# Two attention stages of a transformer layer: operand traffic by element, keys apart from queries, and a reordered end

## The diff under test

The features of queries and keys are ordered by element, then by parity of the head and head, where they were ordered by head and then by element; the two weight matrices are permuted on the host to match. The rotary products, the norms, the split into parts and the layout in device memory follow that order. A tile's four stores of parts become one. Loads of keys are apart from loads of queries: for sequence 0 the first four tiles of keys and the first half of the queries are loaded at once after the fourth tile is stored, then each later tile of keys alone, then the second half of the queries. For sequence 1 the first half of the queries is loaded before the keys, the keys in groups of heads over five tiles, then two tiles, then one, and the second half of the queries last; each step waits for what it reads. In the second attention the tiles beside it start every six steps (65, 71, ... 125), and the parts of a tile (transposes, gate, up, down, output projection) have other places among the steps, with the up projection of one tile and the down projection of the last moved past others at the end.

```diff
@@ -33,8 +33,10 @@
 KS = KR + 2
 GJ = H // 2
 RING = 4
-LOADS = 12
-STORES = 5 * 16
+KEYS = 4 * 16
+QUERIES = 8 * 16
+STORES = 2 * 16
+EARLY = 5
 VG = G * DH
 VB = NG * NT * VG
 EPS = 1e-5
...
@@ -381,16 +385,16 @@
             c = Chain(v, d_chain)
             v.wait_ge(qkv_ready, f + 1)
             half = DH // 2
-            qk = bank[:, 0:2 * D].rearrange("p (h r d) -> p h r d", r=2, d=half)
-            sin_part = qk_sin[:, s, :].rearrange("p (h r d) -> p h r d", r=2, d=half)
+            qk = bank[:, 0:2 * D].rearrange("p (q r d h) -> p q r d h", q=2, r=2, d=half)
+            sin_part = qk_sin[:, s, :].rearrange("p (q r d h) -> p q r d h", q=2, r=2, d=half)
 
             def table(k, n):
-                return rope_sb[:, bass.ds(t * 16 + k * half, n)].unsqueeze(1).to_broadcast([P, 2 * H, n])
-
-            v.tensor_tensor(sin_part[:, :, 0, :], qk[:, :, 1, :], table(3, half), ALU.mult).then_inc(d_chain, 1)
-            v.tensor_tensor(sin_part[:, :, 1, :], qk[:, :, 0, :], table(2, half), ALU.mult).then_inc(d_chain, 1)
-            v.tensor_tensor(qk_cos[:, s, :].rearrange("p (h d) -> p h d", d=DH),
-                            bank[:, 0:2 * D].rearrange("p (h d) -> p h d", d=DH), table(0, DH),
+                return rope_sb[:, bass.ds(t * 16 + k * half, n)].unsqueeze(1).unsqueeze(3).to_broadcast([P, 2, n, H])
+
+            v.tensor_tensor(sin_part[:, :, 0], qk[:, :, 1], table(3, half), ALU.mult).then_inc(d_chain, 1)
+            v.tensor_tensor(sin_part[:, :, 1], qk[:, :, 0], table(2, half), ALU.mult).then_inc(d_chain, 1)
+            v.tensor_tensor(qk_cos[:, s, :].rearrange("p (q d h) -> p q d h", q=2, d=DH),
+                            bank[:, 0:2 * D].rearrange("p (q d h) -> p q d h", q=2, d=DH), table(0, DH),
                             ALU.mult).then_inc(d_chain, 1)
             dst = V[:, bass.ds(b * VB, VB)].rearrange("p (g c) -> p g c", g=NG)[:, :, bass.ds(t * VG, VG)]
             v.tensor_copy(dst, bank[:, 2 * D:3 * D].rearrange("p (g c) -> p g c", g=NG)).then_inc(v_copied, 1)
@@ -402,19 +406,20 @@
 
             r = f % RING
...
                             ALU.bitwise_and).then_inc(high_ready, 1)
 
         def d_low(g, f):
             r = f % RING
             g.wait_ge(high_ready, f + 1)
-            g.tensor_tensor(partsT[:, r, 1, :, :], qkT[:, r, :, :], partsT[:, r, 0, :, :], ALU.subtract).then_inc(low_ready, 1)
...
@@ -447,50 +452,53 @@
         def d_store(sp, b, t, i):
             r, cols = i % RING, slice(t * P, (t + 1) * P)
             sp.wait_ge(low_ready, i + 1)
-            for qk in range(2):
-                for k in range(2):
-                    dst = parts_dram[b, qk * H * PR:(qk + 1) * H * PR, cols]
-                    dst = dst.rearrange("(h k d) n -> k h d n", k=2, d=DH)[k]
-                    sp.dma_start(dst, partsT[:, r, k, qk, :]).then_inc(parts_stored[r], 16)
+            sp.dma_start(parts_dram[b, :, cols].rearrange("(c p) n -> p c n", p=P),
+                         partsT[:, r].rearrange("p q k n -> p (q k) n")).then_inc(parts_stored[r], 16)
             sp.dma_start(shift_dram[0, b * H:(b + 1) * H, cols], shiftT[:, r, :]).then_inc(parts_stored[r], 16)
 
         def operands(a, jp, row, count, heads_of, cols):
...
-        def load_operands(sp, b, heads_of, cols, sem):
-
-
-            def rows(qk, jp, r0, count):
-                view = parts_dram[b, qk * H * PR:(qk + 1) * H * PR, cols]
-                return view.rearrange("(g j r) n -> j r g n", j=2, r=PR)[jp, r0:r0 + count, heads_of]
-
+        def rows(b, qk, jp, r0, count, heads_of, cols):
+
+            view = parts_dram[b, qk * H * PR:(qk + 1) * H * PR, cols]
+            return view.rearrange("(r j g) n -> j r g n", j=2, r=PR)[jp, r0:r0 + count, heads_of]
+
+        def load_keys(sp, b, heads_of, cols, sem):
             for jp in range(2):
                 for copy in range(2):
-                    sp.dma_start(operands(Kop, jp, copy * PR, PR, heads_of, cols), rows(1, jp, 0, PR)).then_inc(sem, 16)
-                sp.dma_start(operands(Qop, jp, 0, PR, heads_of, cols), rows(0, jp, 0, PR)).then_inc(sem, 16)
-                sp.dma_start(operands(Qop, jp, PR, DH, heads_of, cols), rows(0, jp, DH, DH)).then_inc(sem, 16)
-                sp.dma_start(operands(Qop, jp, PR + DH, DH, heads_of, cols), rows(0, jp, 0, DH)).then_inc(sem, 16)
-            load_shift(sp, b, heads_of, cols, sem)
+                    sp.dma_start(operands(Kop, jp, copy * PR, PR, heads_of, cols),
+                                 rows(b, 1, jp, 0, PR, heads_of, cols)).then_inc(sem, 16)
+
+        def load_queries(sp, b, cols, sem):
+
+
+            heads_of = slice(0, GJ)
+            for jp in range(2):
+                sp.dma_start(operands(Qop, jp, 0, PR, heads_of, cols),
+                             rows(b, 0, jp, 0, PR, heads_of, cols)).then_inc(sem, 16)
+                sp.dma_start(operands(Qop, jp, PR, DH, heads_of, cols),
+                             rows(b, 0, jp, DH, DH, heads_of, cols)).then_inc(sem, 16)
+                sp.dma_start(operands(Qop, jp, PR + DH, DH, heads_of, cols),
+                             rows(b, 0, jp, 0, DH, heads_of, cols)).then_inc(sem, 16)
+            load_shift(sp, b, cols, sem)
 
         def rows_of(qk):
...
-        START = {17: 65, 18: 71, 19: 77, 20: 83, 21: 89, 22: 96, 23: 102, 24: 108, 25: 114, 26: 119, 27: 124}
-        OUTPUT = MIXED - 2
+        START = {FIRST + UNITS + k: UNITS * NT + 1 + 6 * k for k in range(LAST - F2)}
+
+        TURN_LATE = {UNITS + 2: 19, UNITS + 5: 23}
         misc = ps[3]
 
         def tail_bank(f):
@@ -542,8 +551,17 @@
 
         def outputs(p):
 
-            i = p - OUTPUT
-            return [i] if 0 <= i < 3 * QT else []
+            i = p - (MIXED - 2)
+            return [i] if 0 <= i < 3 else []
+
+        def late_outputs(p):
+
+            i = p - (MIXED - 1)
+            return [i] if 3 <= i < 3 * QT else []
+
+        def turn_step(u):
+
+            return 3 if u in TURN_LATE else 2
 
 
         @block.sync
@@ -566,10 +584,21 @@
                 sp.dma_start(operands(Kop, jp, KR, 2, slice(0, GJ), slice(0, L)),
                              ones_dram.rearrange("(k g) n -> k g n", k=2)).then_inc(ones_loaded, 16)
 
-            for t in range(NT):
+            def stored(i):
+                sp.wait_ge(parts_stored[i % RING], STORES * (i // RING + 1))
+
+            everyone, half = slice(0, GJ), [slice(0, QC), slice(QC, L)]
+            for t in range(QT):
                 d_store(sp, 0, t, t)
-                sp.wait_ge(parts_stored[t % RING], STORES * (t // RING + 1))
-                load_operands(sp, 0, slice(0, GJ), slice(t * P, (t + 1) * P), tile_loaded[t])
+            for t in range(QT):
+                stored(t)
+            load_keys(sp, 0, everyone, half[0], first_loaded[0])
+            load_queries(sp, 0, half[0], first_loaded[0])
+            for t in range(QT, NT):
+                d_store(sp, 0, t, t)
+                stored(t)
+                load_keys(sp, 0, everyone, slice(t * P, (t + 1) * P), keys_loaded[t - QT])
+            load_queries(sp, 0, half[1], second_loaded[0])
 
             def choose(b):
 
...
-                    load_shift(sp, b, slice(0, GJ), slice(0, L), head_loaded[b])
+                    load_shift(sp, b, slice(0, L), head_loaded[b])
 
             choose(0)
             def store(t):
                 d_store(sp, 1, t, NT + t)
 
-            def stored(t):
-                sp.wait_ge(parts_stored[t % RING], STORES * ((NT + t) // RING + 1))
-
-            def load(g, first, last):
-
-                sp.wait_ge(scores_ready, (NG + g + 1) * (2 * NT))
-                load_operands(sp, 1, slice(2 * g, 2 * g + 2), slice(first * P, last * P), group_loaded[g])
-
-            for t in range(5):
+            def used(units):
+
+                sp.wait_ge(scores_ready, units * 2 * NT)
+
+            def keys(first, last, of, to, loaded):
+                load_keys(sp, 1, slice(2 * first, 2 * last), slice(of * P, to * P), loaded)
+
+            for t in range(QT):
                 store(t)
             for t in range(QT):
-                stored(t)
-            for g in range(3):
-                load(g, 0, QT)
+                stored(NT + t)
+            used(QT)
+            load_queries(sp, 1, half[0], first_loaded[1])
+            store(QT)
+            stored(NT + QT)
+            for g in range(NG - 1):
+                used(NG + g + 1)
+                keys(g, g + 1, 0, EARLY, group_keys[g])
                 if g < 2:
-                    store(5 + g)
-            for t in range(QT, NT - 1):
-                stored(t)
-            for g in range(3):
-                load(g, QT, NT - 1)
-            load(3, 0, QT)
+                    store(EARLY + g)
+            stored(NT + EARLY)
+            stored(NT + EARLY + 1)
+            keys(0, NG - 1, EARLY, NT - 1, late_keys)
             store(NT - 1)
-            stored(NT - 1)
-            load_operands(sp, 1, slice(0, GJ), slice((NT - 1) * P, L), last_loaded)
```

(181 more changed lines are left out.)

3 lines of the change are left out of this document (removed).

## The computation

```python
def attn(x, W_q, W_k, W_v, W_o):
    q, k, v = (split_heads(x @ W.T) for W in (W_q, W_k, W_v))     # 16 heads x 8
    q, k = rope(q), rope(k)                                       # pairs (even, odd)
    w = softmax(einsum('blhd,bshd->bhls', q, k) / sqrt(8))
    return merge_heads(einsum('bhls,bshd->blhd', w, v)) @ W_o.T

def fp4_linear(x, w):          # both rounded to FP4 in blocks of 16
    return einsum('bsk,nk->bsn', fp4(x), fp4(w))

def ffn(x):
    return fp4_linear(silu(fp4_linear(x, w_gate)) * fp4_linear(x, w_up), w_down)

x = x + 0.5 * ffn(layernorm(x))
x = x + attn(layernorm(x), W_q, W_k, W_v, W_o)
x = x + 0.5 * ffn(layernorm(x))        # x: (2, 1024, 128), float32
```

## The kernel as it stood

| | |
|---|---|
| time, median of 3 runs | 495.81 us (494.66 to 500.11) |
| the profiled execution | 491.54 us, span 489.4 us |
| PE (TensorE) busy | 396.5 us, 81% |
| DVE (VectorE) busy | 292.0 us, 60% |
| ACT (ScalarE) busy | 282.1 us, 58% |
| granted TensorE clock, mean | 0.888 of full |
| SyncE's queue | 26,119 packets, 15.96 MB |

### Its profile

The page is one execution under the profiler, slowest core; times in us unless marked ns, Lnnn a source line. Parts: engine busy times, 40 slices in busy tenths (PEclk is TensorE's granted clock), DMA queues, the critical chain, the costliest instruction groups (busy, mean ns, idle before and its releaser), DMA issues.

```text
span 489.4 us, 6784 instructions
## 1 busy us (share of the span) xinstructions
PE 396.5 (81%) x2205; PEld 159.9 (33%) x2205; DVE 292.0 (60%) x1015; ACT 282.1 (58%) x388; POOL 73.1 (15%) x170
## 2 busy tenths in 40 slices
PE   0367567678399999999999978989999999986663
PEld 0234233332132333333333323333333333332342
DVE  4899999744226466465474651653556545554695
ACT  1122221145178788888887864867888888673111
POOL 4012333131020211212211200000110000000200
PEclk9976876658589999999999995999999999898776
DMA  6000033323200000002103331000000010000000
GB/s 184 5 1 0 13 83 102 88 79 102 71 23 0 23 17 7 24 8 60 41 28 87 89 100 39 0 1 0 1 2 0 2 43 7 7 5 0 5 7 16
DMA packets 26732, 16.79 MB, mean 34 GB/s; under 512 B 3828, under 2 KB 25204, under 8 KB 26692
## 3 DMA queue, kind: packets, MB, share of 16 engines
q1 hardware_dynamic: 26119, 15.96, 11.7%
q10 hardware_dynamic: 576, 0.39, 0.3%
HBM read 10.76 MB, written 5.57 MB: 33 GB/s over the span
## 4 chain that ended last, share of the span: by engine, by line
PE 51%; DVE 19%; SPq 13%; ACT 7%; issue 4%; DMA 4%; POOL 1%; DVEq 0%; ACTq 0%; POOLq 0%
PE ps L1102 18%; PE ps L1084 13%; ACT prob L964 7%; PE ps L342 4%; SPq L470 4%; PE ps L299 4%; SPq L454 3%; PE ps L296 3%; PE ps L331 2%; PE ps L377 2%; DMA shift_dram<-shiftT 2%; SPq L471 2%; PE ps L1110 2%; DVE bscale L229 2%; SPq L472 1%
## 5 line engine op out<-in xcount | busy, mean ns | idle before, releaser
L964 ACT ACTIVATE prob<-ps 128x1024 f32<-128x1024 f32 x256 | 247.0, 1026 | 86.2 <-PE ps L1084 85.3
L1102 PE MATMUL ps<-prob,Vop 128*32 128x512 f32 x1024 | 144.2, 637 | 0.0
L1084 PE MATMUL ps<-Qop,Kop 34*128 34x512 f32 x512 | 105.9, 475 | 22.8 <-DMA Qop<-shift_dram 14.4
L1084 PEld LDWEIGHTS ps<-Qop,Kop 34*128 34x128 f32 x512 | 43.1, 193 | 145.8 <-ACT prob L964 109.2
L282 POOL TENSOR_TENSOR rstd<-moments,eps 128x1 f32<-128x1 f32 x48 | 9.1, 189 | 206.1 <-DVE moments L514 141.2
L342 PE MATMUL ps<-wdT,hT 128*128 128x128 f32 (+1 forms) x192 | 34.9, 326 | 4.9 <-ACT hT L213 4.9
L348 DVE SCALAR_TENSOR_TENSOR X<-ps,X 128x128 f32<-128x128 f32 x32 | 9.3, 290 | 45.2 <-PE ps L342 44.9
L296 PE MATMUL ps<-wguT,xT 128*128 128x352 f32 x64 | 31.7, 582 | 3.9 <-ACT xT L213 3.8
L310 DVE SCALAR_TENSOR_TENSOR th<-th,ps 128x352 f32<-128x352 f32 x32 | 16.5, 517 | 30.3 <-ACT th L303 30.3
L342 PEld LDWEIGHTS ps<-wdT,hT 128*128 128x128 f32 (+1 forms) x192 | 28.4, 222 | 17.3 <-ACT hT L213 9.2
L1102 PEld LDWEIGHTS ps<-prob,Vop 128*32 128x32 f32 x1024 | 20.5, 110 | 40.6 <-issue 31.6
(11 more groups left out here) (93 smaller groups left out, 464.2 us busy)
## 6 DMA issues: line engine op xcount, KB each, us to landing
parts_dram<-partsT SPq DMA_DIRECT2D x64, 64.0 KB, 2.0
Kop<-parts_dram SPq DMA_DIRECT2D x52, 64.0 KB
Qop<-parts_dram SPq DMA_DIRECT2D x26, 64.0 KB
Qop<-parts_dram SPq DMA_DIRECT2D x52, 32.0 KB
X<-x SPq DMA_DIRECT2D x2, 512.0 KB, 6.1
Kop<-parts_dram SPq DMA_DIRECT2D x16, 48.0 KB
out<-X SPq DMA_DIRECT2D x1, 512.0 KB, 2.6
out<-X SPq DMA_DIRECT2D x8, 64.0 KB, 1.6
```

What stands on the lines that cost most here:

```text
L964: a.activation(prob[:, step % SLOTS, 2 * pr:2 * pr + 2, :], ps[pr][:, :, :], ACT.Exp, scale=SM_SCALE).then_inc(probs_ready, 1)
L1084: last = pe.matmul(ps[pr][:, q, :], Kop[r0:r0 + KS, gj, st * P:(st + 1) * P], Qop[r0:r0 + KS, gj, half * QC:(half + 1) * QC], start=True, ...
L1102: last = pe.matmul(ps[2][32 * j:32 * j + 32, u % 2, :], Vop[u % 2][:, st, j, :], prob[:, step % SLOTS, j, :], start=(st == 0), stop=(st == ...
```

## Measured

The kernel now needs 5.5% less time.

The kernel after takes 470.34 us (median of 4 runs, 470.10 to 472.48); in the same rounds the kernel before took 497.96 us (494.66 to 501.36). The ratio is 0.945, with a 95% interval of 0.937 to 0.954: 5.5% less time. The two profiled executions lie closer together, 491.54 and 470.11 us, with spans of 489.4 and 468.0 us; what follows places those 21.4 us. The rest of the 27.6 us between the medians is not placed: the timed runs of before are all longer than its profiled one.

A forecast was written before the change was run, and what follows sets the result against it. TensorE sets the pace in both attention stages, about 2.45 us a step, except where operands come late; VectorE bounds feed-forward and tail. Terms 9.8 + 1.5 + 4.6 + 3 + 2 + 1 give 22 us, taken as 20: 476 us, range 469 to 484.

The forecast's parts named there:

- the waits of the first attention: First attention, sequence 0: TensorE's 9.8 us of waits for loads nearly all go, plus 1 to 2 us of half clock.
- strongest way to the other side: Merged store and loads land slowly, step 0 10 us later, new waits in second attention: 500 us; slower by over 1% 0.02.
- The wait for the last tile: Second attention: the 4.6 us wait for the last tile's load goes, and 3 us of half clock behind it come back.
- The spacing of the tiles: Tiles beside the second attention, where steps were five apart: the new spacing gives 1 us.
- The end: After the last step: last values, turn and divide go ahead of the last tile's transposes; some 2 us come out.

## Looking back

### Why the prediction was right in sum, and wrong in its largest term

The forecast was 476 us with a range of 469 to 484, and the kernel took 470.34 us. That the sum held is luck: one term that was about 9 us too large stood against others that were about 9 us too small together.

**The main cause of the gain is that TensorE stopped waiting at four places of the second attention, and that its clock no longer fell behind each wait.** Before, it waited 4.6 us for the last tile's loads, 1.8 us for VectorE's copy of a unit's result, and 1.0 us twice for a quantisation, all in that stage. In the profiled executions those stretches got shorter by 8.9, 3.5 and 4.9 us, 17.3 of 21.4 us, and the granted clock stayed at 1.00 from 121 to 431 us. Three runs show it by parts. With only the last tile's loads moved ahead of another group's, the kernel before took 9.6 us less (484.95 against 494.51 us). With the two turns of a unit (the steps that transpose its result) no longer put off, the kernel after took 481.53 us, 11.2 us more; two waits of 1.8 us came back, and the stretches around them grew by 3.5 and 6.6 us. With two gaps of five steps between its last tiles, it took 473.76 us, 3.4 us more by the medians and nearer 8 us by the ratios to the kernel before, and two waits of 1.2 us came back. The parts don't add up to the whole. The kernel before had no wait where the second of the two turns collides; that its gap of seven steps there (89 to 96) avoided it is a reading of its schedule that no run tested.

**The step that failed: the waits of the first attention, counted as nearly all gone, 9.8 us and 1.5 us of clock.** They gave 2.3 us at most, and the last keys landed at 132.4 us, not near 120. What was right in it: a tile's chain of store, landing and loads fell from 9.1 us to between 4.3 and 5.7 us. With only the four stores put back the kernel took 475.40 us, 5.1 us more by the medians, of which its trace shows at most 3.3 us in this stage. What was missed is that the first four tiles now go as one block behind the fourth store: 12 loads, 2.1 MB in all, that took until about 113 us to drain, held step 0 back from 102.3 to 114.6 us, and held the fifth tile's two stores, which landed after 10 and 19 us. With the same four tiles loaded one by one behind their stores, the kernel took 460.83 us, 9.5 us less than the kernel after by the medians and 7.2 us by the spans. Step 0 then started at 103.6 us, the last keys landed at 117.4 us and step 8 started at 128.4 us, 9.3 us earlier than in the kernel before: without the block the term of 11.3 us would have been about right. The forecast had named slow loads and a step 0 some 10 us later as the first half of its strongest way to the other side, but gave it no place in the sum. That half came true and cost the first attention's gain; the other half, new waits in the second attention, did not.

**The wait for the last tile, 4.6 us and 3 us of clock: right in its mechanism, and 1.3 us too small.** It gave 8.9 us in the trace. The forecast took it that TensorE did two thirds of its work at half clock; 4.3 us lost in the 10 us at 0.50 are nearer six tenths done. With the load moved alone, 4.1 us less wait made eight steps 8.0 us shorter. The granted clock was 0.50 (1.2 of 2.4 GHz) from 295 to 304 us behind the wait, and 1.00 in the run where the wait was 0.5 us. The Trainium skill's page "TensorE: Matmul & The Clock Gate", section "HAM oscillation — how this bites in real kernels", says that a wait for data can drop the engine to half clock, so that the work behind it starts slow. The trace agrees.

**The spacing of the tiles, 1 us: the mis-sized term.** It was less than the two waits of 1.0 us for a quantisation that it stood for, and the wait of 1.8 us for VectorE's copy had no term at all. Even gaps and the late turns gave 8.4 us together (3.5 at steps 80 to 84, 4.9 at 116 to 127), since the wait of 1.8 us and the first of 1.0 us were followed by half a clock as well.

**The end, 2 us: right.** From the last step on, the kernel after gained another 2.0 us (19.4 to 21.4). No run put the old end back alone, but the stretch from the last step to the end is 46.9 and 46.8 us in the two kernels with the old order, and 44.7 to 45.1 us in the five with the new one. The chain of the kernel after there (start, length, what):

```profile
428.34 0.29 DVE bscale L235
428.63 0.12 DVE rden L851
...
428.78 0.29 DVE A L856
429.07 0.44 DVE th L238
...
431.61 0.92 PE ps L335 x3
```

The divide (rden, A) sits between two operations of the last quantisation, and the transposes (L335) come behind it; before they stood ahead of the last values.

How the collision was removed is seen on VectorE's timeline. Before, the copy to Osb came behind all of a quantisation and the turn waited; after, it comes in the middle. First before, then after:

```profile
327.66 0.68 DVE L808 COPY Osb<-ps 128x512 f32<-128x512 f32 x1
```

```profile
313.45 0.14 DVE L235 RECIPROCAL bscale_a<-bscale_a 128x8 f32<-128x8 f32 x1
313.52 0.63 DVE L843 COPY Osb<-ps 128x512 f32<-128x512 f32 x1
314.07 0.52 DVE L238 SCALAR_TENSOR_TENSOR th<-th,bscale 128x352 f32<-128x352 f32 x1
```

Still open is why the block of loads drained at 72 to 123 GB/s. That it was the block is shown; what in it sets the rate was not tried. Its packets of 2 KB took 258 ns each on average from 89.5 to 108 us. Packets of 2 KB in the kernel before, in the loads for two heads at a time, took 110 ns, and those of 512 bytes 29 ns, so the packet's length alone doesn't explain it; the engines were busy only 32% of the time there (280 to 290 us). Each of the block's ten large loads writes only 16 or 8 partitions. The trace's 123 GB/s, then 72 GB/s toward the end of the block, are near that, though above both; no run here changed the partitions. Also open is how the shorter chain of a tile divides between its fewer stores and its fewer loads, and what the new order of the features does by itself: no run put the loads or the order back alone.

### What to carry to other kernels

Where TensorE is full, count a wait of it at its length and the half clock behind it, even when it is short: here single waits of 1.0 to 4.6 us mostly cost 3 to 9 us, and one of 1.0 us less than 2. Before a number of loads is merged into one large block, look at what stands behind it in the queue and at how much time the transfers had beside other work: loads spread over the production of the tiles were hidden, the same bytes in one block at its end were not. Fewer issues pay where the queue is a chain of store, landing and load, and only if the chain's first link isn't made later.

### What the runs showed of the hardware that was not expected

- Waits of 1.0 to 1.8 us were enough for the granted clock to fall to 0.50, in the kernel before (a wait of 1.0 us, then 0.58 from 420 to 423 us) as in the run with two gaps of five steps (1.2 us, then 0.50 for 9 us) and in the run with the turns not put off (1.8 us, then 0.50 from 381 to 391 us). Yet another wait of 1.0 us in the kernel before, up to 435.4 us, left the clock at 1.00 from 435 to 445 us. Whether a short wait costs clock was not the same each time.
- Full DMA engines said little of the rate: 1.07 of their time for 123 GB/s in the block, 0.37 for 108 GB/s with packets of 512 bytes in the kernel before.
- A small store can wait long behind loads that were issued before it on the same queue: 8 KB behind the block of 2.1 MB landed after 19 us, and after 2.0 us where the same bytes had been loaded tile by tile.
- The same instructions did not take the same time twice: in three profiled executions of kernels that are the same up to there, step 8 started at 135.4, 137.1 and 137.8 us. The medians of before and after moved by 27.6 us, their profiled spans by 21.4 us. Differences of one or two microseconds between two single traces are not safe.
